# Attention of a decoder layer: the product with V moved one step later, between Q and K, with whole V and O tiles

## What was changed

The product with V of a step (`mix`) now runs in the next step, between Q and K of the step after. A tile of V or O is computed whole, after K, and the transposes come last in a step. Tile 0 of V of a batch is computed in the last step of the batch before, tile 1 in the batch's own first step, and the O tiles of the preceding batch in its second and third step. ScalarE and VectorE follow: each step begins with the split of the preceding step's pt, and q, z and k are split after the exponentials or the normalisation. The weight units are now Q and K of head 0, V, Q and K of heads 1 to 3, O, and are split at other places in the queues. The arithmetic is the same.

```diff
--- before.py
+++ after.py
@@ -36,11 +36,12 @@
 FC = FF // P
 ABS_COLS = DIM * FF // P // (GROUPS * BATCH)
 HALVES = (range(0, 2), range(2, 4))
-
-
-
-SPLIT_LAST = ((0, 1, 2), (3, 4, 5), (6, 7), (8, 9))
-SPLIT_FIRST = ((10, 11), (), (12, 13, 14, 15), ())
+UNIT_V, UNIT_O = 2, 12
+
+
+
+SPLIT_LAST = ((0, 1), (2, 3, 4, 5), (6, 7), (8, 9))
+SPLIT_FIRST = ((10, 11), (), (), (12, 13, 14, 15))
 SPLIT_BEFORE = range(0, 10)
 
 
@@ -232,10 +233,16 @@
             column = (b.hg * 3 + kind) * GH + h
             return bias_all[:, column:column + 1] if isinstance(column, int) else bias_all[:, bass.ds(column, 1)]
 
-        UNIT_V, UNIT_QK, UNIT_O = 0, 4, 12
-
         def unit_qk(kind, h):
-            return UNIT_QK + 2 * h + kind
+            return kind if h == 0 else 4 + 2 * h + kind
+
+        def step_before(b, h):
+
+            return (b, h - 1) if h else (b.prev(), GH - 1)
+
+        def step_after(b, h):
+
+            return (b, h + 1) if h + 1 < GH else (b.next(), 0)
 
         s_const = sem("s_const")
         s_primed = sem("s_primed")
@@ -522,19 +529,17 @@
 
                 project(ps_k if part else ps_q, part, h, b, s_k if part else s_q)
 
-            def values(b, tt, part):
+            def values(b, tt):
                 n = TPB * b.all + tt
-                if part == 0:
-                    pe.wait_ge(s_x, after(b.all + 1))
-                    pe.wait_ge(s_vlo, after(n))
-                for c in HALVES[part]:
+                pe.wait_ge(s_x, after(b.all + 1))
+                pe.wait_ge(s_vlo, after(n))
+                for c in range(CH):
                     if b.first:
                         pe.wait_ge(s_wlo, after(b.hg * UNITS + UNIT_V + c + 1))
                     x = [x[:, b.slot, c, tt * P:(tt + 1) * P] for x in (x_hi, x_lo)]
                     w = [w[:, UNIT_V + c, :] for w in (w_hi, w_lo)]
                     mm = mm3(ps_v[:, :], x, w, c == 0, c == CH - 1)
-                if part == 1:
-                    mm.then_inc(s_v, 1)
+                mm.then_inc(s_v, 1)
 
             def scores(b, h):
                 n = GH * b.all + h
@@ -566,47 +571,49 @@
                     mm = mm3(ps_z[:, kt * P:SEQ], v, p, kt == 0, kt == TPB - 1)
                 mm.then_inc(s_z, 1)
 
-            def outputs(b, tt, part):
-                if part == 0:
-                    if tt == 0:
-                        pe.wait_ge(s_zlo, after(GH * b.all + GH))
-                    pe.wait_ge(s_acc, after(TPB * b.all + tt))
-                for h in HALVES[part]:
+            def outputs(b, tt):
+                if tt == 0:
+                    pe.wait_ge(s_zlo, after(GH * b.all + GH))
+                pe.wait_ge(s_acc, after(TPB * b.all + tt))
+                for h in range(GH):
                     if b.first:
                         pe.wait_ge(s_wlo, after(b.hg * UNITS + UNIT_O + h + 1))
                     z = [x[:, b.slot, h, tt * P:(tt + 1) * P] for x in (z_hi, z_lo)]
                     w = [x[:, UNIT_O + h, :] for x in (w_hi, w_lo)]
                     mm = mm3(ps_o[:, :], z, w, h == 0, h == GH - 1)
-                if part == 1:
-                    mm.then_inc(s_o, 1)
+                mm.then_inc(s_o, 1)
 
             pe.wait_ge(s_primed, 2)
-            for tt in range(TPB):
-                for part in range(2):
-                    values(Batch(0), tt, part)
             for part in range(2):
                 queries_keys(Batch(0), 0, part)
+            values(Batch(0), 0)
 
             def attend(b):
                 for h in range(GH):
                     scores(b, h)
-                    nb, nh = (b, h + 1) if h + 1 < GH else (b.next(), 0)
-                    if not (b.end and h + 1 == GH):
-                        queries_keys(nb, nh, 0)
-                        queries_keys(nb, nh, 1)
-                    for part in range(2):
-                        if h < TPB and not (b.start and b.first):
-                            outputs(b.prev(), h, part)
-                        if h >= TPB and not b.end:
-                            values(b.next(), h - TPB, part)
-                        if part == 0:
-                            transposes(b, h)
-                    mix(b, h)
+                    more = not (b.end and h + 1 == GH)
+                    if more:
+                        queries_keys(*step_after(b, h), 0)
+                    if not (b.start and b.first and h == 0):
+                        mix(*step_before(b, h))
+                    if more:
+                        queries_keys(*step_after(b, h), 1)
+                    if h == 0:
+                        values(b, 1)
+                    elif b.end:
+                        if h >= TPB:
+                            outputs(b.prev(), h - TPB)
+                    elif h <= TPB:
+                        if not (b.start and b.first):
+                            outputs(b.prev(), h - 1)
+                    else:
+                        values(b.next(), 0)
+                    transposes(b, h)
 
             over_groups(pe, attend)
+            mix(Batch(BATCH - 1, 0, GROUPS - 1), GH - 1)
             for tt in range(TPB):
-                for part in range(2):
-                    outputs(Batch(BATCH - 1, 0, GROUPS - 1), tt, part)
+                outputs(Batch(BATCH - 1, 0, GROUPS - 1), tt)
 
             def transpose_rows(rows, slot, base):
 
@@ -856,7 +863,7 @@
                     elif UNIT_V <= u < UNIT_V + CH:
                         act.wait_ge(s_v, after(hg * TILES))
                     else:
-                        act.wait_ge(s_k, after(hg * STEPS - GH + (u - UNIT_QK) // 2 + 1))
+                        act.wait_ge(s_k, after(hg * STEPS - GH + (0 if u < UNIT_V else u // 2 - 2) + 1))
                 nc.scalar.copy(w_hi[:, u, :], w_raw[:, u % RING, :]).then_inc(s_whi, 1)
 
             def qk_hi(b, h, part):
@@ -911,8 +918,6 @@
                 split_w(0, u)
             act.wait_ge(s_const, 64)
             act.wait_ge(s_primed, 2)
-            for tt in range(TPB):
-                v_split(Batch(0), tt)
             qk_hi(Batch(0), 0, 0)
             qk_hi(Batch(0), 0, 1)
             for u in SPLIT_BEFORE[6:]:
@@ -920,23 +925,29 @@
 
             def attend(b):
                 for h in range(GH):
+                    later_step = not (b.start and b.first and h == 0)
+                    more = not (b.end and h + 1 == GH)
+                    if later_step:
+                        pt_split(*step_before(b, h))
+                    if h < TPB:
+                        v_split(b, h)
                     exps(b, h)
-                    if not (b.end and h + 1 == GH):
-                        nb, nh = (b, h + 1) if h + 1 < GH else (b.next(), 0)
-                        qk_hi(nb, nh, 0)
-                        qk_hi(nb, nh, 1)
-                    pt_split(b, h)
+                    if more:
+                        qk_hi(*step_after(b, h), 0)
+                    if later_step:
+                        z_split(*step_before(b, h))
+                    if more:
+                        qk_hi(*step_after(b, h), 1)
                     for u in SPLIT_FIRST[h] if b.first else ():
                         split_w(b.hg, u)
                     for u in SPLIT_LAST[h] if b.last and not b.end else ():
                         split_w(b.hg + 1, u)
-                    if h >= TPB and not b.end:
-                        v_split(b.next(), h - TPB)
-                    z_split(b, h)
                     if h == 1:
                         sum_abs(b)
 
             over_groups(act, attend)
+            pt_split(Batch(BATCH - 1, 0, GROUPS - 1), GH - 1)
+            z_split(Batch(BATCH - 1, 0, GROUPS - 1), GH - 1)
 
 
             act.wait_ge(s_acc, after(GROUPS * TILES))
@@ -1191,36 +1200,44 @@
 
             def attend(b):
                 for h in range(GH):
+                    later_step = not (b.start and b.first and h == 0)
+                    more = not (b.end and h + 1 == GH)
+                    stats_too = isinstance(b.hg, int) and b.hg == GROUPS - 1 and not b.first and not b.end
+                    if later_step:
+                        pt_split(*step_before(b, h))
                     row_max(b, h)
-                    if isinstance(b.hg, int) and b.hg == GROUPS - 1 and not b.first:
-                        if 1 <= h <= TPB:
-                            row_stats_1(b.prev(), h - 1)
-                        elif h == GH - 1:
-                            keep_stats_1(b.prev())
-
-                    if b.first and not (h == 0 and b.start):
-                        for u in SPLIT_FIRST[h - 1] if h else SPLIT_LAST[GH - 1]:
-                            split_w(b.hg, u)
-                    if b.last and h and not b.end:
-                        for u in SPLIT_LAST[h - 1]:
-                            split_w(b.hg + 1, u)
-                    more = not (b.end and h + 1 == GH)
-                    nb, nh = (b, h + 1) if h + 1 < GH else (b.next(), 0)
-                    if more:
-                        qk_lo(nb, nh, 0)
```

(37 more changed lines are left out.)

## The computation

```python
q = jnp.einsum('bpd,hde->bphe', x, W_Q) + b_Q
k = jnp.einsum('bpd,hde->bphe', x, W_K) + b_K
v = jnp.einsum('bpd,hde->bphe', x, W_V) + b_V
scores = jnp.einsum('bqhe,bkhe->bhqk', q, k) / ATTN_SCALE
scores = jnp.where(causal, scores, IGNORE)
attn = jax.nn.softmax(scores, axis=-1)
z = jnp.einsum('bkhe,bhqk->bqhe', v, attn)
out = jnp.einsum('bqhe,hed->bqd', z, W_O) + b_O
x = _layernorm(x + out)
```

## Baseline

| what | value |
|---|---|
| time, median of 3 runs | 2915.61 us (2914.1 to 2917.36) |
| profiled execution: its span | 2912.4 us |
| PE busy | 2821.6 us (97%) |
| PE weight loads busy | 2472.9 us (85%) |
| VectorE busy | 1667.2 us (57%) |
| ScalarE busy | 1154.5 us (40%) |
| GpSimd busy | 404.5 us (14%) |
| DMA, mean over the span | 36 GB/s |

### Profiler output for the unedited kernel

One profiled execution on the slowest core, in us unless ns is written; L12 is line 12 of the kernel. 1 busy time (PEld: TensorE's weight loads), 2 busy tenths in 40 slices (PEclk: granted clock), 3 DMA queues, 4 the chain that ended last, 5 costly groups with the idle time before them and its releaser, 6 DMA issues.

```text
span 2912.4 us, 51448 instructions
## 1 busy us (share of the span) xinstructions
PE 2821.6 (97%) x17778; PEld 2472.9 (85%) x17778; DVE 1667.2 (57%) x4206; ACT 1154.5 (40%) x3038; POOL 404.5 (14%) x282
## 2 busy tenths in 40 slices
PE   7999999999999999999999999999899989999998
PEld 6888888888888888888888888878788877888886
DVE  5555555555555655555565565657677777444344
ACT  4444444444444544444454444435433322223231
POOL 2212111010010101101011010104422210000000
PEclk9999999999999999999999999999899999999999
DMA  3101111100001200000120000003200013000000
GB/s 128 49 33 49 33 33 62 42 27 18 20 25 33 70 18 21 24 18 27 33 71 19 18 27 18 20 26 101 87 29 29 14 36 84 29 15 14 14 14 29
DMA packets 45407, 106.21 MB, mean 36 GB/s; under 512 B 5169, under 2 KB 13617, under 8 KB 45105
## 3 DMA queue, kind: packets, MB, share of 16 engines
q1 hardware_dynamic: 45360, 105.62, 11.4%
HBM read 97.21 MB, written 8.39 MB: 36 GB/s over the span
## 4 chain that ended last, share of the span: by engine, by line
PE 67%; issue 21%; DVE 7%; ACT 4%; POOL 1%; DVEq 0%; DMA 0%; ACTq 0%; POOLq 0%
PE psum L505 21%; PE psum L507 20%; PE psum L506 20%; PE psum L554 3%; DVE probs L1127 2%; DVE q_lo L1096 1%; PE psum L615 1%; ACT q_hi L867 1%; DVE probs L1126 1%; ACT probs L882 1%; ACT z_hi L896 1%; DVE psum L1118 1%; DVE w_lo L1092 1%; PE psum L720 1%; ACT probs L880 0%
## 5 line engine op out<-in xcount | busy, mean ns | idle before, releaser
L507 PE MATMUL psum<-x_hi,w_lo 128*128 128x256 f32 x2048 | 580.1, 283 | 0.0
L505 PE MATMUL psum<-x_hi,w_hi 128*128 128x256 f32 x2048 | 579.6, 283 | 0.5 <-DVE w_lo L1092 0.5
L506 PE MATMUL psum<-x_lo,w_hi 128*128 128x256 f32 x2048 | 579.8, 283 | 0.0
L505 PEld LDWEIGHTS psum<-x_hi,w_hi 128*128 128x128 f32 x2048 | 392.6, 192 | 0.8 <-DVE w_lo L1092 0.7
L507 PEld LDWEIGHTS psum<-x_hi,w_lo 128*128 128x128 f32 x2048 | 392.8, 192 | 0.0
L506 PEld LDWEIGHTS psum<-x_lo,w_hi 128*128 128x128 f32 x2048 | 392.4, 192 | 0.0
L1096 DVE SCALAR_TENSOR_TENSOR q_lo<-psum,bias_all,q_hi 128x256 fp32r<-128x256 f32 x256 | 123.8, 484 | 307.8 <-ACT q_hi L867 307.8
L401 POOL CAST x_hi<-x_raw 128x1024 fp32r<-128x1024 f32 x63 | 67.8, 1076 | 1613.2 <-PE psum L507 1608.5
L806 PE MATMUL psum<-xt_hi,f_w 128*128 128x512 f32 x704 | 277.1, 394 | 7.9 <-DVE xt_lo L1231 6.2
L1133 DVE TENSOR_TENSOR pt_lo<-psum,pt_hi 128x384 fp32r<-128x384 f32 x256 | 142.7, 557 | 246.2 <-ACT pt_hi L889 246.2
L806 PE MATMUL psum<-xt_lo,f_w 128*128 128x512 f32 x704 | 275.6, 391 | 0.0
(11 more groups left out here) (159 smaller groups left out, 6743.6 us busy)
## 6 DMA issues: line engine op xcount, KB each, us to landing
x_raw<-in_xT SPq DMA_DIRECT2D x64, 512.0 KB, 3.7
w_raw<-in_w_attn SPq DMA_DIRECT2D x64, 256.0 KB, 2.8
ctx_raw<-in_ctxT SPq DMA_DIRECT2D x32, 512.0 KB, 3.4
w_abs<-in_w_abs SPq DMA_DIRECT2D x64, 132.0 KB, 2.1
f_raw<-in_w_ffn SPq DMA_DIRECT2D x33, 256.0 KB, 3.0
acc<-in_x SPq DMA_DIRECT2D x16, 512.0 KB, 4.8
out<-y SPq DMA_DIRECT2D x32, 256.0 KB, 2.1
wgo_raw<-in_w_gate SPq DMA_DIRECT2D x1, 1024.0 KB, 4.9
```

The source lines that it names most:

```text
L505: pe.matmul(out_ap, lh, rh, start=first, stop=False, skip_group_check=True)
L506: pe.matmul(out_ap, lh, rl, start=False, stop=False, skip_group_check=True)
L507: return pe.matmul(out_ap, ll, rh, start=False, stop=last, skip_group_check=True)
```

## Timing with the edit

Run time went down by 1.0%.

The changed kernel takes 2887.41 us (median of 4 runs, 2885.06 to 2888.37) against 2916.42 us before (2914.1 to 2917.36): a ratio of 0.990 with a 95% interval of 0.9886 to 0.9914, 29 us less. The profiled execution's span fell from 2912.4 to 2884.8 us, by 27.6 us.

A forecast was written before the change was run, and what follows sets the result against it. TensorE was taken to bound the attention stage; 36 us gained of the steps' 41 us loss and 4 us at the two ends gave 2915.6 - 40 = 2876 us, 8 in 10 between 2866 and 2895.

The forecast's parts named there:

- Of 41 us I count 36 as gained: Attention steps: waits cost 0.16 us a step, 41 us over 256 steps, of which 36 us would go.
- both kinds that the prediction named: TensorE's waits: transposes on the normalised probabilities, 42.7 us in 85; before head 0's product with V, 59 of 0.37 us.
- the check of what each product needs in the new order: Product with V gets pt_lo some 0.8 us early; K's low half comes about 1 us before the next scores.
- The change takes no matmul away: Attention steps on TensorE: no matmul is removed; a step without a long wait takes 7.40 us.
- 4 us at the two ends: The two ends, where the last softmax now runs beside an output tile: 4 us gained.
- cover: TensorE's work over the softmax grows from 4.3 to 6.4 us against a 3.2 us VectorE chain; estimated slack 2 us.
- The way to the other side: K's low half, last in ScalarE's and VectorE's queues, misses the scores by 0.2 us a step: 2927 us; slower 0.05.

## Afterwards

### Why the prediction came out as it did

The prediction said 2876 us, 2866 to 2895, faster by 40 us; the kernel became faster by 29 us, 2887.41 us. Direction and range were right. Three terms of the sum were not, and they partly cancelled. That the time fell into the range is in part luck: with the new wait of 35 us and nothing else amiss it would have been 2911 us, outside, and 28 us of gains that were not in the sum made up for most of it.

**What made the kernel faster.** TensorE bounds the attention stage (its matmuls were busy 1479.7 of 1500 us, at a granted clock of 1.00), and its waits in the old order went. The largest, the transposes' wait for the normalised probabilities, cost about 20 us: in the old kernel with nothing changed but VectorE's order, normalisation ahead of the next Q's low part, 248 steps took 19.8 us less and the time was 2890.72 us. The wait came where that late normalisation met GpSimd's cast of a coming batch's x, in head 2's steps, and took up to 1.53 us instead of 0.74. The wait ahead of head 0's product made 11 us (that step fell from 7.57 to the 7.40 us of an undisturbed one), the start and the end of the attention stage gained 15 us in the traces, and an undisturbed step became 0.07 us shorter, 17 us in all. Against that stands a new wait of 35 us.

**"Of 41 us I count 36 as gained" in the steps.** The old waits were sized well (37 us in 248 steps), and both kinds that the prediction named went. But the steps gained only 12.6 us net. The step that failed is the check of what each product needs in the new order: it looked at the transposed probabilities and at K's low half, and both did come early (the low part of the probabilities 0.8 us, K's 1.5 us in the step that was read). It left out V. The second V tile is now computed in the batch's own first step, one step ahead of the product that reads it, and VectorE split it third, behind the probabilities and the row maxima. The product of head 0 waited, and that step took 7.89 instead of 7.33 us in every batch. With that tile split first on ScalarE and VectorE, and nothing else changed, the kernel took 2852.23 us, 35 us less, and every step 7.33 us. That settles this wait; the label "issue" that the profile gives it is no cause.

**"The change takes no matmul away", so an undisturbed step stays at 7.40 us.** No matmul went, yet the step fell to 7.33 us, 17 us over 248 steps that were not in the sum. With the transposes put back into the middle of the tile it was 7.37 us, so their place makes 0.03 of it: the cut tile takes 0.12 us more, scores that follow a tile rather than the transposes 0.09 us less. The rest is the scores' and the product's new neighbours, less what it costs to put the product between Q and K; it was read from the starts and not tried by itself.

**"4 us at the two ends."** By the traces 15 us: 10 at the start and 5 at the end, once the 3.4 us of work that the new order moves from one to the other is counted. No run isolated this; the start can be read from PE's timeline of the old kernel, where the second V tile has to wait until the first is split out of the one buffer for V:

```profile
12.96 0.39 PE L506 MATMUL psum<-w_lo,x_hi 128*128 128x512 f32 x1
13.19 0.40 PE L507 MATMUL psum<-w_hi,x_lo 128*128 128x512 f32 x1
15.43 0.47 PE L505 MATMUL psum<-w_hi,x_hi 128*128 128x512 f32 x1 [1.84 <-issue]
...
16.92 0.63 PE L507 MATMUL psum<-w_hi,x_lo 128*128 128x512 f32 x1
17.35 0.63 PE L505 MATMUL psum<-w_hi,x_hi 128*128 128x512 f32 x1
```

After the idle 1.84 us the first starts lie 0.23 to 0.30 us apart, but from 16.50 to 19.48 us it is 0.43: TensorE's lower level of 1.2 GHz. The busy time by stretch has it in the granted clock (third column from the end), 0.91 in each of the first two 20 us of the old kernel and 1.00 in the changed one:

```profile
0.00:20.00 20.00, 9.58 (x26) 7.35 (x27) 6.61 (x8) 6.23 (x9) 4.32 (x8) 0.91 0.78 259
20.00:40.00 20.00, 14.12 (x98) 12.84 (x96) 12.03 (x30) 9.57 (x24) 4.82 (x3) 0.91 0.33 100
```

```profile
0.00:20.00 20.00, 11.52 (x68) 10.87 (x69) 10.50 (x18) 10.20 (x20) 4.76 (x8) 1.00 0.77 266
20.00:40.00 20.00, 16.67 (x122) 14.97 (x121) 14.35 (x37) 10.51 (x34) 8.84 (x6) 1.00 0.58 200
```

Both kernels begin at the lower level, which this column does not hold: until 12.5 us their starts lie 0.43 us apart for 512 columns and 0.21 for 256. Ahead of the second fall, between 20 and 40 us, TensorE had been idle for 1.80 and 1.16 us (matmuls at 30.37 and 32.08). By the column the two falls cost the old kernel at most 2 x 0.09 x 20 = 3.6 us, an estimate. The rest is shorter waits: those of PE's weight loads up to 60 us, without the first one, are 11.9 us in the old kernel and 5.2 in the changed one.

The Trainium skill ("TensorE: Matmul & The Clock Gate", Part 1) gives the idle or cold state as 1.2 GHz and the busy one as 2.4. The spacing of 0.43 us for 512 columns (1.2 a nanosecond) agrees with the first, and that of 0.23 us (2.2 a nanosecond) comes near the second.

In the changed kernel TensorE does Q and K of head 0 first, which need two weight units and not four, and between the first V tile and the second it has scores, Q and K to do.

**The explanation of the old wait.** The prediction gave it to cover, 4.3 against 6.4 us of TensorE's work over the softmax. That holds as far as it goes: the changed kernel with VectorE's old order took 2890.14 us, no wait for the probabilities came back, and 2.4 us lay between the end of the normalisation and the transposes, where 2 us had been estimated. But it was not the only way, as the run with VectorE's order alone showed. The old chain held a detour, for VectorE waited for the high part of q from ScalarE, with the exponentials already done, before it normalised. The detour alone was covered: heads 1 and 3 had it, and 0.38 us to spare. It waited where the detour brought the normalisation beside GpSimd's cast, which starts 3.9 us into head 2's step. The prediction counted a scaling of 1.13 us instead of 0.35 but did not say what stretched it. In the changed kernel the normalisation ends 3.73 us into that step and the cast starts at 4.63, so the two no longer meet. This is read from the traces; no run moved the cast alone.

**The way to the other side**, K's low half missing the next scores, did not occur: no such wait is in the list from 60 to 1840 us.

### What to carry to other kernels

When work is moved between stages of a pipeline, list for every consumer all its operands, and for each the place of its producer in the in-order queue of its engine: here the one operand that was not looked up, V, was the one that came late. When one kind of step waits and the others with the same chain do not, look for what a further engine does at that moment, before the chain is taken to be too long. A wait on one engine can be taken away by giving that engine more to do, or by putting the work it waits for ahead of unrelated work in another engine's queue; the second is one line, so it is worth trying first. Sort steps by kind and take medians: a mean of 7.51 us hid 0.56 us in one step of four.

### What the runs showed that was not expected

A wait label can mislead where several semaphores stand ahead of one instruction: 31.7 us under "issue" were a wait for VectorE, as moving its work showed. The Trainium skill ("Perfetto Trace Analysis", Per-engine timelines) says that the semaphore wait lies outside the window that the profiler reports for a matmul; the rows here agree, for the idle time stands before the weight load at 1016.64 and no record covers it.

Normalising beside GpSimd's work can take several times as long, and this was behind the old kernel's largest wait, although the profile puts that wait down to VectorE. In a step of head 2 of the old kernel VectorE's scaling of 128x128 probabilities took 0.90 us, beside a cast of x on GpSimd that ended 0.08 us before it; in the steps without the cast it takes 0.29 us. The next scaling in that step, which had begun 0.08 us ahead of GpSimd's next instruction, took its usual 0.34 us. At the start of the changed kernel the same scaling took 1.77 us:

```profile
20.20 1.77 DVE L1137 TENSOR_SCALAR probs<-probs,inv 128x128 f32<-128x128 f32 x1
```

```profile
19.49 2.40 POOL L410 TENSOR_TENSOR x_lo<-x_raw,x_hi 128x1024 fp32r<-128x1024 f32 x1
```

GpSimd's split of x ends at 21.89 us, VectorE's scaling at 21.97. In the 248 steps of the changed kernel it does not happen: no normalisation takes over 0.76 us there.
